# A two-layer graph network on one core: the first filter product from stacked fp32r parts, and a new order of all queues

## The chip, the cores and the metric

The kernel runs on one core of one Trainium2 chip. The metric is the device time of one execution in microseconds (us); lower is better. A core has a matrix engine (TensorE, in the profile PE, its weight loads PEld), VectorE (DVE), ScalarE (ACT), GpSimd (POOL) and SyncE (SP), which here issues all the DMAs. The engines run side by side and meet only in semaphores: each has a queue of its own that is worked off in order.

## The reference

There are 64 graphs of 128 nodes with 128 features. Cut to what matters:

```python
h = relu(layernorm(x))
# layer 0: a filter network on the edge weights e = A = adj
g  = exp(coeff * (e[..., None] - offsets) ** 2)        # 64 Gaussians of every edge
h1 = ssp(einsum('bijg,fg->bijf', g, W1) + b1)          # the "first product"
Wf = (einsum('bijf,gf->bijg', h1, W2) + b2) * A        # the "filters"
y  = einsum('bjf,bijf->bif', h @ Wa.T, Wf * A)         # the messages, summed
x  = x + ssp(y @ Wd1.T + bd1) @ Wd2.T + bd2
# layer 1: two steps of swish((adj @ h) @ W + b) on relu(layernorm(x))
x  = x + step(step(relu(layernorm(x))))
```

`ssp` is softplus minus log 2. `adj` is sparse, so the kernel lists the edges of a graph in T = 1280 slots (10 tiles of 128, `TILES`) and computes the filters of the listed edges alone.

## The kernel before

**Tiling.** A batch is one graph. The loop is a software pipeline of steps: step b expands batch b's edge list, while older batches are in later stages of it. Two batches make a pair, so an even and an odd step together are the period of the program. A `Batch` object carries the number; `b + -3` is three batches ago. `steps` runs NB + 8 = 72 steps.

**Inside a step.** A step has five sub-steps of two tiles (t = 0, 2, 4, 6, 8). In each TensorE does `expands(b, t)` (for each of two tiles a 128 x 128 one-hot `Q` times the parts of the node data in fp32r, 384 and 256 columns, into the PSUM tile `psT`), `filter_pair` (batch b-3: hidden values times `W2T`, fp32) and `scatter_pair` (batch b-3 or b-4: messages times `Wsc` into `psY`). ScalarE copies what was expanded to SBUF (`chunk_copies(b, t + 1)`, tile `KG`, line 950), VectorE then makes the weights of the edges and their values (`list_edges`: `Wsc` and, summed, the column `eT`) and the messages (`message`). Everything else stands in gaps between these, in an order written out by hand: `even_step` and `odd_step` of each engine. An expand waits for the edge lists of four tiles before (semaphore `w_d`), since `psT` has four banks.

**The path of the edge values.** The column form `eT` [128 x 10] of batch m is to become a row that all of 64 Gaussians read. In step m+1 TensorE transposes `eT` (`edge_rows`, line 401, into a part of the bank `psX`), ScalarE copies the row to `erow` (line 962), SyncE stores it to DRAM (line 302, 5 KB) and, when it has landed (semaphore `e_out`), reads it back twice broadcast over 64 partitions each (`eb`, line 308): partitions 0 to 63 hold the even tiles' edges, 64 to 127 the odd tiles'. ScalarE squares (`squares(m)`, line 967, at the end of step m+1) and takes the exponential (`gaussians`, line 955, in step m+2 behind its first copy) into `gau`, which holds both batches of the pair.

**The first product.** In the steps m+2 `first_product` takes the pair's 10 column blocks in three visits, `VISITS = [(0, 4), (4, 7), (7, 10)]`: one in the even step (behind `filter_pair(b, 4)`) and two in the odd one. Each visit is one fp32 matmul for each half s, with 64 rows of `W1T` and 64 rows of `gau`, into `psX[:, s]`. ScalarE turns `psX` into hidden values in two operations (`hidden`: `ex`, line 899, and `hid`, line 904). `offsets` of the next pair uses the same bank `psX`.

**GpSimd** has, in an even step b, `mask(b+2)`, `deviations` of the second layernorm, `centred(b+4)` (the first layernorm), `split_adjacency(b+2)` and the result of a pair; in an odd step `split_features`, the second bias `rfb`, the input bias `xb` and the squared adjacency `adjQ`. **SyncE** has in step b the loads, the store of `eT`'s row for m = b-1, a wait for it, and the two broadcasts. A second block for inputs of another kind follows, which a flag read from memory skips here.

## Time and profile before

| | before |
|---|---|
| median of 3 runs | 779.18 us (777.05 to 779.79) |
| the profiled execution's own time | 780.13 us |
| its span in the profile | 778.4 us, granted TensorE clock 0.993 |
| busy TensorE (matmul) / weight loads | 757.0 us (97%) / 668.0 us (86%) |
| busy VectorE / ScalarE / GpSimd | 657.0 us (84%) / 646.1 us (83%) / 344.1 us (44%) |
| DMA | 40.68 MB, mean 52 GB/s, the queue's packets 17.0% of 16 engines |

The span lies 1.7 us under the time of the same execution. The profile is of one execution. The rows of the timeline give start and length of a merged group of instructions in microseconds from the span's start; the distance from one TensorE group's start to the next one's is what a group costs there, since the groups' ends overlap.

### The profile page before, as it was taken

How to read it: one execution, taken by the hardware profiler on the slowest of the kernel's cores; microseconds unless marked ns; L12 is line 12 of the kernel's file. 1: busy time of each engine (PE TensorE's matmuls, PEld its weight loads, DVE VectorE, ACT ScalarE, POOL GpSimd, SP SyncE). 2: the span in 40 equal slices, each digit the busy share in tenths (PEclk: the TensorE clock that was granted, in tenths of full speed). 3: DMA queues.
4: the chain of work that ended last, by engine and by line, in shares of the span. 5: the costliest groups of instructions: out<-in, count | busy, mean ns of one | idle time of the engine just before them, and what ended most of it. 6: DMA issues, size and time to landing. Idle time of an engine off the chain costs nothing.

```text
span 778.4 us, 20913 instructions
## 1 busy us (share of the span) xinstructions
PE 757.0 (97%) x5730; PEld 668.0 (86%) x5730; DVE 657.0 (84%) x2863; ACT 646.1 (83%) x1283; POOL 344.1 (44%) x611
## 2 busy tenths in 40 slices
PE   7799999999999999999999999999999999999995
PEld 7588888898898899889888988989888988998874
DVE  4678888889888889988888888889898888888762
ACT  2677898888889888888888988988888898889863
POOL 5724345534435554443554443455444345522211
PEclk9899999999999999999999999999999999999998
DMA  3112112112212202121210221121122121011200
GB/s 112 55 56 57 38 57 63 47 43 62 64 39 63 63 26 62 63 61 42 62 60 29 63 62 48 53 64 49 40 63 63 39 63 57 27 47 49 57 8 15
DMA packets 47026, 40.68 MB, mean 52 GB/s; under 512 B 4800, under 2 KB 38208, under 8 KB 46912
## 3 DMA queue, kind: packets, MB, share of 16 engines
q1 hardware_dynamic: 46912, 39.35, 17.0%
q8 instruction: 49, 0.80, 0.4%
q14 instruction: 65, 0.53, 0.2%
HBM read 34.81 MB, written 4.52 MB: 51 GB/s over the span
## 4 chain that ended last, share of the span: by engine, by line
PE 93%; ACT 2%; DVE 2%; issue 1%; DMA 1%; POOL 0%; SPq 0%; DVEq 0%; ACTq 0%; POOLq 0%
PE psT L333 43%; PE psY L333 22%; PE psM L333 14%; PE psX L333 11%; PE psX L401 1%; PE psM L418 1%; PE psM L429 1%; DMA eb<-edge_values 0%; DVE msg L647 0%; DMA cst<-in_packed 0%; ACT KG L950 0%; DVE Wsc L639 0%; DVE zs L681 0%; ACT zln L930 0%; ACT hid L904 0%
## 5 line engine op out<-in xcount | busy, mean ns | idle before, releaser
L333 PE MATMUL psT<-parts,Q 128*128 128x384 f32 (+1 forms) x1280 | 266.8, 331 | 6.4 <-DVE Wsc L639 5.4
L950 ACT ACTIVATE KG<-psT 128x512 f32<-128x512 f32 x320 | 188.8, 590 | 67.2 <-PE psT L333 62.7
L639 DVE SCALAR_TENSOR_TENSOR Wsc<-KG,cst,psT 128x128 f32<-128x128 f32 x640 | 195.8, 344 | 29.8 <-ACT KG L950 22.6
L333 PEld LDWEIGHTS psT<-parts,Q 128*128 128x128 f32 x1280 | 191.7, 191 | 11.4 <-DVE Wsc L639 4.0
L333 PE MATMUL psY<-Wsc,msg 128*128 128x128 f32 x1280 | 198.3, 278 | 0.0
L647 DVE SCALAR_TENSOR_TENSOR msg<-psT,eT,KG 128x128 f32<-128x128 f32 x640 | 194.4, 345 | 1.7 <-PE psY L333 1.4
L333 PE MATMUL psT<-wT,hid 128*128 128x128 f32 x1280 | 194.8, 275 | 0.2 <-DVE msg L647 0.2
L333 PEld LDWEIGHTS psY<-Wsc,msg 128*128 128x128 f32 x1280 | 168.2, 192 | 18.1 <-issue 16.3
L333 PEld LDWEIGHTS psT<-wT,hid 128*128 128x128 f32 x1280 | 171.8, 191 | 2.7 <-issue 0.9
L1103 POOL TENSOR_SCALAR tt<-mv 128x2 f32<-128x2 f32 x32 | 7.5, 233 | 276.8 <-DVE mv L629 276.8
L899 ACT ACTIVATE ex<-psX,cst 128x768 f32<-128x768 f32 (+1 forms) x96 | 92.5, 963 | 4.5 <-PE psX L333 4.4
L904 ACT ACTIVATE hid<-ex,half_c 128x768 f32<-128x768 f32 (+1 forms) x96 | 95.8, 998 | 0.0
L333 PE MATMUL psX<-gau,wT 64*128 64x384 f32 (+1 forms) x384 | 95.4, 574 | 0.2 <-issue 0.2
L665 DVE TENSOR_SCALAR Q<-Qdist,oo 128x1280 fp32r<-128x1280 uint16 x64 | 60.8, 949 | 0.0
L1177 POOL TENSOR_TENSOR rfb<-rf,row_bc 128x256 f32<-128x256 f32 x32 | 28.9, 904 | 67.7 <-PE psY L333 67.7
L1122 POOL TENSOR_SCALAR h<-xin,tt 128x128 f32<-128x128 f32 x64 | 53.7, 844 | 3.3 <-PE psM L575 3.3
L967 ACT ACTIVATE dsq<-eb,cst 128x640 f32<-128x640 f32 x64 | 53.3, 832 | 1.1 <-DMA eb<-edge_values 1.1
L639 DVE DVE_READ_ACCUMULATOR Wsc<-KG,cst,psT 128x1 f32 x640 | 53.2, 83 | 0.0
L955 ACT ACTIVATE gau<-dsq 128x640 f32<-128x640 f32 x64 | 47.1, 736 | 0.0
L685 DVE SCALAR_TENSOR_TENSOR zsig<-zs,zln 128x256 f32<-128x256 f32 x64 | 32.7, 511 | 11.5 <-ACT zln L930 11.4
L333 PEld LDWEIGHTS psX<-gau,wT 64*128 64x128 f32 x384 | 29.1, 186 | 14.2 <-issue 6.6
L333 PE MATMUL psM<-cst,hnT 128*128 128x128 f32 x256 | 39.4, 276 | 1.4 <-DVE x L740 0.8
(102 smaller groups left out, 1167.3 us busy)
## 6 DMA issues: line engine op xcount, KB each, us to landing
eb<-edge_values SPq DMA_DIRECT2D x128, 160.0 KB, 3.1
adjin<-in_adj SPq DMA_DIRECT2D x32, 128.0 KB, 3.1
xin<-in_x SPq DMA_DIRECT2D x32, 128.0 KB, 3.0
xpost<-in_x SPq DMA_DIRECT2D x32, 128.0 KB, 2.9
out<-res SPq DMA_DIRECT2D x32, 128.0 KB, 2.9
edge_values<-erow SPq DMA_DIRECT2D x64, 5.0 KB
iota<-in_slots SPq DMA_DIRECT2D x1, 320.0 KB, 5.2
cst<-in_packed SPq DMA_DIRECT2D x1, 320.0 KB, 5.9
```

The lines of the kernel that those rows point to most:

```text
L333: return nc.tensor.matmul(o, a, b, start=start, stop=stop)
L639: v.scalar_tensor_tensor(Wsc[b.p4][:, t * P:(t + 1) * P], KG[b.p4][:, t, 0, :], tcol[:, t:t + 1], psT[:, bank(b, t), 1, :], ALU.is_equal, ...
L647: v.scalar_tensor_tensor(msg[:, u % 5, :], psT[:, bank(b, t), 3, :], eT[e.p4][:, e_column(u):e_column(u) + 1], KG[e.p4][:, u, 1, :], ALU.m ...
L665: v.tensor_scalar(Q[m.p2][:, :], Qdist[:, :].bitcast(U16), begin, end, ALU.add, ALU.is_lt)\
L685: v.scalar_tensor_tensor(zsig[:, :, :], zs[:, :, :], 0.0, zln[:, :, :], ALU.min, ALU.subtract)\
L899: a(ex[:, :, 0:(stop - start) * P], psX[:, :, 0:(stop - start) * P], ACT.Exp, bias=b1c)\
L904: a(hid[:, :, start * P:stop * P], ex[:, :, 0:(stop - start) * P], ACT.Ln, bias=half_c[:, :], scale=0.5).then_inc(S["hid_d"], 1)
L950: a(KG[b.p4][:, t - 1:t + 1, :, :], psT[:, k:k + 2, 0:3:2, :], ACT.Copy).then_inc(S["gc_d"], 1)
L955: a(gau[:, f.p2, :], dsq[:, :], ACT.Exp, scale=COEFF).then_inc(S["gau_d"], 1)
L967: a(dsq[:, :], eb[m.p2][:, :], ACT.Square, bias=neg_off).then_inc(S["dsq_d"], 1)
L1122: g.tensor_scalar(h1[:, k, :], xin[f.pp][:, k, :], tt1[:, 1, k:k + 1], 0.0, ALU.add, ALU.max)\
L1177: g.tensor_tensor(rfb[r.pp][:, :, :], rf[r.pp][:, :, :], b2_bc, ALU.mult)\
```

## The change

- **Numbers.** `gaussians` now writes a tile `gau` of one batch. GpSimd splits it (`split_gaussians`): five casts of 128 columns to fp32r (`gau_hi`) and five subtractions (`gau_lo`). It reads `gau` with a step of five elements (20 bytes), since the edge values now come in another order. W1 is split once in the same way into `W1hl`.
- **Stacking.** SyncE copies the parts with four DMAs of [64 x 640] in a batch (`stack`) to `gstack`, whose rows 0 to 63 are the high and 64 to 127 the low parts, for each half s and each batch of the pair.
- **First product.** Four visits, `VISITS = [(0, 3), (3, 5), (5, 8), (8, 10)]`, two for each batch of a pair and all of 128 rows in fp32r; each visit has four matmuls (high and low part of W1, for each s). The first visit of a step stands behind `filter_pair(b, 6)`, the second behind `scatter_pair(b, 8)`; they wait for all four copies of the batch.
- **Edge values.** The transpose on TensorE and the copy `erow` are gone. SyncE stores `eT` itself (256 runs of 20 bytes) as soon as `w_d` says that batch b-1 is listed.
- **SyncE's order** in step b: store of `eT` of m = b-1; the two copies of the high parts of f = b-2, behind GpSimd's casts; the wait for the store; the two broadcasts of m; the two copies of the low parts of f, behind GpSimd's subtractions; the output's store.
- **Orders.** `squares(m)` stands before the copy of t = 7 instead of at the end of the step, `gaussians(m)` right behind that copy, one step earlier than before. GpSimd begins each step with `split_gaussians`. The adjacency's copy, the statistics, `owners` and `distances` move on VectorE. `rfb` and `adjQ` have three buffers. `LAG` is 0 and changes nothing.
- **End.** There are NB + 10 steps, and SyncE's wait for the output stores moves from the end of the main block behind the reading of the flag.

```diff
-        gau = sb("gau", [P, 2, HALF])
+        gau = sb("gau", [P, HALF])
+        gau_hi = sb("gau_hi", [P, HALF], F32R)
+        gau_lo = sb("gau_lo", [P, HALF], F32R)
+        gstack = sb("gstack", [P, 2, 2, HALF], F32R)
+        W1hl = sb("W1hl", [P, 2, P], F32R)
...
-        VISITS = [(0, 4), (4, 7), (7, 10)]
+        VISITS = [(0, 3), (3, 5), (5, 8), (8, 10)]
...
+            def stack(f, part, src, ready):
+
+                sp.wait_ge(S[ready], TILES // 2 * (f.n + 1))
+                wait(sp, S["x_d"], 8 * f.pair - (0 if f.p2 else 4))
+                for s in range(2):
+                    sp.dma_start(gstack[part * NG:(part + 1) * NG, s, f.p2, :].bitcast(F32),
+                                 src[s * NG:(s + 1) * NG, :].bitcast(F32)).then_inc(S[f"gs_in{f.p2}"], 16)
...
-                    sp.wait_ge(S["erow_d"], m.n + 1)
-                    sp.dma_start(e_dram[bass.ds(m.n, 1)].rearrange("b t p -> (b t) p"), erow[m.p2][:, :])\
-                      .then_inc(S["e_out"], 16)
+                    sp.wait_ge(S["w_d"], TILES * (m.n + 1))
+                    sp.dma_start(e_dram[bass.ds(m.n, 1)].rearrange("b s p i -> (b p) s i"),
+                                 eT[m.p4][:, :].rearrange("p (s i) -> p s i", s=2)).then_inc(S["e_out"], 16)
+                f = b + -2
+                if f.within(NB):
+                    stack(f, 0, gau_hi, "ghi_d")
+                if m.within(NB):
                     sp.wait_ge(S["e_out"], 16 * m.n + 16)
...
+                if f.within(NB):
+                    stack(f, 1, gau_lo, "glo_d")
...
-            def first_product(b, c, k):
+            def first_product(c, k, offs):
...
-                for s in range(2):
-                    last = mm(psX[:, s, 0:(stop - start) * P], W1T[s * NG:(s + 1) * NG, :],
-                              flat[s * NG:(s + 1) * NG, start * P:stop * P])
-                    last.then_inc(S["x_d"], 1)
+                pe.wait_ge(S[f"gs_in{k // 2}"], 64 * c + 64)
+                pe.wait_ge(S["oo_d"], min(offs, NB // 2))
+                wait(pe, S["ex_d"], 4 * c + k)
+                for w in range(2):
+                    for s in range(2):
+                        flat = gstack[:, s, :, :].rearrange("p g n -> p (g n)")
+                        last = mm(psX[:, s, 0:(stop - start) * P], W1hl[:, w, :],
+                                  flat[:, start * P:stop * P], w == 0, w == 1)
+                        if w == 1:
+                            last.then_inc(S["x_d"], 1)
...
+            def split_gaussians(f):
...
+                pool.wait_ge(S["gau_d"], f.n + 1)
+                if f.n:
+                    before = f + -1
+                    pool.wait_ge(S[f"gs_in{before.p2}"], 64 * before.pair + 64)
+                by_tile = gau[:, :].rearrange("p (q i) -> p i q", q=P)
+                hi, lo = (k[:, :].rearrange("p (i q) -> p i q", q=P) for k in (gau_hi, gau_lo))
+                blocks = TILES // 2
+                for i in range(blocks):
+                    g.tensor_copy(hi[:, i, :], by_tile[:, i, :]).then_inc(S["ghi_d"], 1)
+                for i in range(blocks):
+                    pool.wait_ge(S["ghi_d"], blocks * f.n + i + 1)
+                    g.tensor_tensor(lo[:, i, :], by_tile[:, i, :], hi[:, i, :], ALU.subtract)\
+                     .then_inc(S["glo_d"], 1)
```

## Rows read from the trace of the kernel before

**Rows 1.** Windows, one pair of steps: length, busy PE, PEld, DVE, ACT, POOL, clock, DMA.
```profile
399.64:422.53 22.89, 22.89 (x176) 20.29 (x174) 20.31 (x91) 20.02 (x41) 10.76 (x19) 1.00 0.17 53
```

**Rows 2.** Timeline, TensorE, an odd and an even step (start, length, instructions).
```profile
399.64 0.83 PE L333 MATMUL psT<-parts,Q 128*128 128x384 f32 x4
...
402.72 0.27 PE L401 MATMUL psX<-cst,eT 128*10 128x128 f32 x1
402.83 0.38 PE L429 MATMUL psM<-cst,h 128*128 128x128 f32 x2
...
403.41 0.83 PE L333 MATMUL psT<-parts,Q 128*128 128x384 f32 x4
404.18 0.92 PE L333 MATMUL psX<-gau,wT 64*128 64x384 f32 x4
405.02 0.70 PE L333 MATMUL psM<-yT,wT 128*128 128x256 f32 x2
...
406.59 0.84 PE L333 MATMUL psT<-parts,Q 128*128 128x384 f32 x4
...
411.66 0.83 PE L333 MATMUL psT<-parts,Q 128*128 128x384 f32 x4
...
417.04 1.13 PE L333 MATMUL psX<-gau,wT 64*128 64x512 f32 x4
418.10 0.49 PE L333 MATMUL psY<-adjQ,rfb 128*128 128x128 f32 x2
...
422.16 0.61 PE L333 MATMUL psY<-Wsc,msg 128*128 128x128 f32 x4
422.53 0.83 PE L333 MATMUL psT<-parts,Q 128*128 128x384 f32 x4
423.20 0.61 PE L333 MATMUL psT<-wT,hid 128*128 128x128 f32 x4
423.64 0.61 PE L333 MATMUL psM<-cst,hnT 128*128 128x128 f32 x4
```

**Rows 3.** Groups by form, ScalarE: the first operation of a visit, by its size.
```profile
L899 ACT ACTIVATE ex<-psX,cst 128x768 f32<-128x768 f32 x64 | 57.3, 895 | 2.5 <-PE psX L333 2.4
L899 ACT ACTIVATE ex<-psX,cst 128x1024 f32<-128x1024 f32 x32 | 35.2, 1100 | 2.0 <-PE psX L333 2.0
```

**Rows 4.** Instructions of four tiles on GpSimd: ns min/median/max, first and last start.
```profile
L1184 POOL TENSOR_TENSOR xb<-xpost,row_bc x64: 446/452/700, 62.3 to 753.3; 128x128 f32<-128x128 f32 x64
...
L1094 POOL CAST parts<-adjT x32: 392/554/1005, 8.9 to 692.9; 128x256 fp32r<-128x256 f32 x32
L1096 POOL TENSOR_TENSOR parts<-adjT,parts x32: 727/735/742, 9.7 to 693.4; 128x256 fp32r<-128x256 f32 x32
...
L1122 POOL TENSOR_SCALAR h<-xin,tt x64: 712/722/1273, 6.7 to 670.2; 128x128 f32<-128x128 f32 x64
```

**Rows 5.** Timeline, GpSimd, the even step from 411.66.
```profile
415.85 0.23 POOL L1103 TENSOR_SCALAR tt<-mv 128x2 f32<-128x2 f32 x1 [8.64 <-DVE mv L629]
...
417.39 0.23 POOL L1117 TENSOR_SCALAR tt<-mv 128x2 f32<-128x2 f32 x1
...
420.41 0.55 POOL L1094 CAST parts<-adjT 128x256 fp32r<-128x256 f32 x1
```

**Rows 6.** Timeline, VectorE, the same step.
```profile
418.38 0.42 DVE L697 COPY adjT<-psM 128x256 f32<-128x256 f32 x1
```

**Rows 7.** Timeline, SyncE's DMA issues, the odd step from 399.64.
```profile
403.32 0.31 SPq L302 DMA_DIRECT2D edge_values<-erow  x1
404.57 1.09 SPq L308 DMA_DIRECT2D eb<-edge_values  x2
```

**Rows 8.** DMA issues of the page: KB each, median us from issue to landing.
```profile
eb<-edge_values SPq DMA_DIRECT2D x128, 160.0 KB, 3.1
```

**Rows 9.** Timeline, SyncE, the last output's store.
```profile
774.56 0.37 SPq L314 DMA_DIRECT2D out<-res  x1
```

**Rows 10.** Waits of SyncE: total us, times, longest.
```profile
SPq L328 <- DMA out<-res: 1.4, 1, 1.4
```

326 lines of the change are left out of this document (159 added, 167 removed).

## The prediction

> **What bounds the kernel now.** I read a window over one pair of steps first, since the program repeats in pairs: TensorE is busy for all of the pair's 22.89 us, VectorE for 20.3, ScalarE for 20.0, GpSimd for 10.8 [rows 1]. So TensorE's queue sets the end, the others stand 2.5 us and more behind it, and GpSimd has room. Then the timeline of TensorE gives what each group costs, from start to start, and where it stands in its step: the odd step begins at 399.64, the even one at 411.66, the next odd one at 422.53, so they last 12.02 and 10.87 us [rows 2]. The reader should see two things: the groups follow without gaps, and the first product costs more than its own length. Then GpSimd's and VectorE's timelines of the even step [rows 5, 6] and SyncE's of the odd one [rows 7] give the times at which the parts of the new chain can be ready.
>
> **TensorE: what goes and what comes.** A visit of three blocks costs 0.84 us (404.18 to 405.02), and the expand ahead of it takes 0.77 us (403.41 to 404.18) instead of the 0.67 of another (422.53 to 423.20) [rows 2]; I put the 0.10 to the visit: 0.94. The one of four blocks costs 1.06 (417.04 to 418.10) and, with the same 0.10, 1.16. A pair has two and one: 3.04 us. A transpose of `eT` costs 0.11 (402.72 to 402.83), two of them 0.22. In all 3.26 us go.
>
> The new visits are fp32r matmuls over 128 rows, as the expands are. An expand group moves 2 x (384 + 256) = 1280 columns in 0.67 us, while the scatter ahead of it takes 0.37 (422.16 to 422.53) instead of an fp32 group's 0.44 (423.20 to 423.64), so its own price is 0.59 or 0.46 ns a column. A pair's four visits have 10 blocks x 128 columns x 2 halves x 2 parts of W1 = 5120 columns: 2.36 us. TensorE thus gains 3.26 - 2.36 = 0.90 us a pair, if nothing waits. The price could lie between 0.42 (the slope that would leave nothing for the switch) and 0.52 ns (the whole 0.67), which makes the gain 0.6 to 1.1 us.
>
> New positions. In the odd step the expand of t = 6 begins 6.95 us in (406.59); without the visit ahead of it and the transpose 5.90; then an expand (0.59) and a filter group (0.44): the odd batch's first visit is due 6.95 us into the step. In the even step the scatter of t = 4 begins 6.44 us in (418.10), without visit and transpose 5.17; with that scatter (0.7), an expand, the ranks (0.2) and a filter group some 7.1 us. The even step shrinks to 10.87 - 1.16 - 0.11 + 2.36/2 = 10.8 us.
>
> **GpSimd.** It gets ten operations a batch of 128 columns; none is in the trace. A subtraction: `xb`, 128 columns and two inputs, takes 0.452 us, a 256-column subtraction 0.735 [rows 4], so 0.17 is fixed. A cast: the 256-column one takes 0.392 at best, with the same fixed part 0.28 for 128 columns. The reads have a step of 20 bytes, which no row shows, and share ports with VectorE's work (the cast's median is 0.554, its longest 1.005). I take 0.30 and 0.50, so 4.0 us for a batch; the bounds are 0.20 (half the cast) and 0.45 from below, 0.55 (the 256-column median) and 0.72 (the dearest operation of 128 columns, `h`) from above: 3.25 to 6.35 us. GpSimd's busy time a pair grows from 10.8 to 18.8 us of some 22. That is no bound by itself; its order is.
>
> The Trainium skill, GPSIMD Engine Reference, section on performance pitfalls for Q7 kernels, says that a read whose step is over 8 bytes costs about 2.9 instead of 1.9 cycles an element. By that an operation of 128 columns takes an estimated 0.11 us longer and the batch 1.1 us; no row shows it yet.
>
> In the even step GpSimd waits for VectorE's statistics until 4.2 us in (415.85) [rows 5]; the new order puts 0.5 to 0.9 us of VectorE work ahead of them. Those operations take 1.54 us (to 417.39), so to about 6.5. `split_adjacency` now comes next and needs `adjT`, which VectorE copies at 6.72 to 7.14 us in [rows 6]; the new order has it right behind the second lists, so between 6.3 and 7.0. Cast and subtraction take 1.3, `centred` 3.0 (417.39 to 420.41), the pair's result 0.74 (as the other 256-column operation): GpSimd leaves the even step 11.4 to 12.2 us after its start, take 11.8. That is 1.0 us into the odd step (0.6 to 1.4). **There `split_gaussians` of the odd batch begins**, not at the end of the exponential, which is done earlier.
>
> **SyncE and the DMAs.** Two issues take 1.09 us, a landing 3.1 us from its issue [rows 7, 8], so the second of two copies of 160 KB lands 0.55 + 3.1 = 3.65 us after GpSimd's last subtraction (3.5 to 3.75; the output's and inputs' loads of 128 KB take as long). A batch moves 640 KB more. In the odd step the low parts land at 1.0 + 4.0 + 3.65 = 8.65 us. The visit is due at 6.95: **TensorE waits 1.7 us**, and behind it stand the scatter and all later expands, for which ScalarE and VectorE then wait.
>
> For the even step `gau` is ready 1 to 1.5 us before it starts and GpSimd is free, so the subtractions end 2.5 to 3 us in. SyncE decides there: the lists of the batch before end 1.0 to 1.4 us in, the store issues (0.3), two high copies (1.1), two broadcasts (1.1), the first low copy (0.55), and 3.1 us later the second has landed: 7.2 to 7.6, against 7.1. The store takes 1.25 us from issue to the next issue behind its wait (403.32 to 404.57) [rows 7] and lies behind the high copies' issues. So 0.1 to 0.5 us of wait. It is not added: it lengthens the even step behind `adjT`, so GpSimd is free that much earlier in the odd one. The sum of both waits is set by the odd chain, 1.7 us a pair.
>
> What is queued behind SyncE's new waits: the wait for the casts holds the broadcast, to 3.6 us into the odd step; it lands near 7.4, where `squares` stands ahead of the copy of t = 7. ScalarE stops there for about a microsecond, and then the lists; the wait of TensorE covers it, as the next expands need those lists only in the next step.
>
> **Other engines.** ScalarE: `ex` takes 895 ns for 768 columns and 1100 for 1024 [rows 3], so 0.28 fixed; a fourth visit adds that twice, and the copies of the row (0.26 each) go: nothing net, at most +0.5 us in 22, hidden under TensorE. VectorE loses nothing; GpSimd's reads may hold its two-input operations for some 0.1 us each, under 1 us in a pair, hidden as long as the pair is over 21.5 us. The third buffers and `e_out` for `et_d` release earlier than needed: nothing.
>
> **Ends.** Behind the last expands the steps are shorter and the same chain of edge values, splits and copies is bare in two steps: 7.2 against 4.8 us in the first, less than 1 us in the second: +3 us. At the very end the store is issued at 774.56 [rows 9], SyncE waits 1.4 us for it behind the 0.37 of its issue [rows 10], and the span ends 2.0 us later at 778.4 with the flag's reading. The latter now runs beside the store: -1.5 us (0 to -2).
>
> **The sum.** Pair: 22.89 - 0.90 + 1.7 = 23.69 us, +0.80. Thirty pairs (steps 4 to 64): +24 us. With +3 and -1.5: +25.5 on the profiled execution's 780.13 is 805.6. That execution lies 0.95 us over the median of the runs, so **804 us** (+3.2%). The wait of a pair from the near bounds: 0.6 + 3.25 + 3.5 - 6.95 = 0.4 us, which gives 765; from the far ones 1.4 + 6.35 + 3.75 - 6.95 = 4.55, which gives 890. Break-even is a wait of 0.85 us. A measurement can tell from no change about 0.5%, that is 4 us.
>
> **Rivals.**
> 1. *The chain is early enough* (faster). If GpSimd gets through the even step near 11 us and its operations cost 0.25 and 0.45, the wait falls under 0.7 us. With no wait at all the pair takes 22.0 us: 780.13 - 27 + 1.5 - 0.95 = 754. For it: GpSimd's even tail in this trace holds operations drawn out by VectorE (`h` 722 at the median, 1273 at most [rows 4]), which move apart in the new order; against it: the 4.0 us of splits and 3.65 of copies stand in any case, and 6.95 us is all there is. Chance 0.27, 754 to 775.
> 2. *The two cancel*: a wait of 0.7 to 1.0 us, 775 to 783. Chance 0.12.
> 3. *The strided reads cost more*: at 0.40 and 0.60 us an operation the batch's splits take 5.0 us, the wait is 2.7 us, and the time 834, with GpSimd some 85% busy. Chance 0.12, over 825. (This is what the rule of the Trainium skill's GPSIMD Engine Reference on steps over 8 bytes comes to.)
> 4. *The new matmuls don't run in one pass*: at the fp32 group's 0.44 us for 512 column passes, 0.87 ns, 5120 columns cost 4.45 us, the pair +1.2 us before any wait, and the time is 818 or more. The expands, of the same type, speak against it [rows 2]. Chance 0.02.
> 5. *My forecast*, a wait of 1.0 to 2.4 us a pair: 784 to 825. Chance 0.47.
>
> Faster by over 0.5% is rival 1: 0.27. Within 0.5%: 0.12. Slower: 0.12 + 0.02 + 0.47 = 0.61. The range, 757 to 836, reaches over rivals 1 and 2 and to the strided reads' first price; for slower alone it would be 785 to 836.
>
> **What the profile after would show.** TensorE's busy time falls by about 28 us, visits of fp32r at 0.7 (three blocks) and 0.5 us (two), and none of line 401. TensorE's idle time ahead of `psX` is 40 to 60 us in total, released by the DMA into `gstack`, longer in odd steps. GpSimd is near 600 us busy, its casts 0.3, its subtractions 0.5 us; it starts the odd split 1 us into the step. SyncE waits for `glo`, and `squares` waits for `eb`. If TensorE's wait ahead of `psX` is under 0.7 us a pair, the forecast is wrong, and the term to look at is GpSimd's leaving of the even step or the price of a split.

## The result and the profile after

| | before | after |
|---|---|---|
| median | 779.48 us (777.05 to 780.52, 4 runs) | 879.93 us (870.77 to 882.24, 4 runs) |
| the profiled execution's own time | 780.13 us | 881.71 us |
| its span, granted clock | 778.4 us, 0.993 | 879.7 us, 0.97 |

The kernel after takes 1.128 times as long, with a 95% interval of 1.1228 to 1.1332. It is slower by 100 us, where 25 were forecast. The direction was right, the size was not. Two runs of later kernels are in the slow state and left out of their medians and ratios, one of v3 (1837.17 us) and one of v8 (863.77 us, which is the one that was profiled).

The page's first part shows that only GpSimd has much more to do (623.7 us instead of 344.1). TensorE is busy for about as long as before, and it, VectorE and ScalarE stand idle for longer.

```profile
PE 759.8 (86%) x5794; PEld 722.3 (82%) x5794; DVE 657.7 (75%) x2863; ACT 665.0 (76%) x1283; POOL 623.7 (71%) x1253
```

The window over one pair (columns as in [rows 1]) says the same of the steady loop. TensorE no longer fills the pair, and the DMA engines' share went from 0.17 to 0.40.

```profile
403.04:428.59 25.55, 22.46 (x176) 21.49 (x175) 20.06 (x90) 20.74 (x41) 19.98 (x42) 1.00 0.40 100
```

This pair takes 25.55 us. The mean of 29 pairs, from first visit to first visit of the even steps, is 25.70, and 22.78 before. The first visit to the first product stands at 37.9 us (32.4 before), the last at 845.8 (743.4 before): 5.5 of the 101.3 us of span were lost ahead of the loop, 96.9 in it, and 1.1 won behind it.

Where the loop lost them stands in the waits (us in total, times, longest). The waits for copies into `gstack` are new, and the others have grown; this is the first one's row before:

```profile
DVE Wsc L639 <- ACT KG L950: 22.6, 48, 2.7
```

And after:

```profile
DVE Wsc L644 <- ACT KG L951: 124.6, 93, 3.7
PEld psX L348 <- DMA gstack<-gau_lo: 96.5, 61, 4.5
...
ACT dsq L961 <- DMA eb<-edge_values: 27.5, 30, 3.6
...
SPq L314 <- DVE Wsc L644: 441.3, 64, 9.8
SPq L324 <- DMA edge_values<-eT: 28.4, 39, 1.6
...
SPq L297 <- POOL gau_hi L1156: 6.1, 8, 3.9
SPq L297 <- POOL gau_lo L1159: 1.2, 1, 1.2
```

TensorE's weight loads wait 96.5 us for the copies of the low parts, in 61 of 64 steps. The wait of VectorE for ScalarE's copy is, I take it, its echo: the expands behind the visit are late. The last two rows are the telling ones. SyncE, which issues the low copies, waits for GpSimd's casts in 8 steps and for its subtractions in one. So GpSimd is in time, and the lateness arises in SyncE's queue and behind its issues.

The timeline of TensorE, the visits of one pair (steps begin at 403.04 and 415.53):

```profile
411.51 0.97 PE L348 MATMUL psX<-gstack,W1hl 128*128 128x384 f32 x4 [0.98 <-DMA gstack<-gau_lo]
412.32 0.61 PE L348 MATMUL psY<-Wsc,msg 128*128 128x128 f32 x4
...
414.61 0.72 PE L348 MATMUL psX<-gstack,W1hl 128*128 128x256 f32 x4
415.17 0.60 PE L348 MATMUL psM<-adjT,hs 128*128 128x128 f32 x4
...
422.21 0.66 PE L348 MATMUL psT<-wT,hid 128*128 128x128 f32 x4
424.94 0.96 PE L348 MATMUL psX<-gstack,W1hl 128*128 128x384 f32 x4 [2.07 <-DMA gstack<-gau_lo]
```

From start to start a visit of three blocks costs 0.81 us and one of two blocks 0.56. The even step's first visit comes 9.41 us into its step, behind a filter group of 0.44 that began at 422.21. Without the wait it would begin 7.1 us in.

The timeline of SyncE's issues for the same two steps, the counterpart of [rows 7]:

```profile
403.65 0.36 SPq L314 DMA_DIRECT2D edge_values<-eT  x1
404.11 1.11 SPq L297 DMA_DIRECT2D gstack<-gau_hi  x2
406.31 1.10 SPq L324 DMA_DIRECT2D eb<-edge_values  x2
407.51 1.18 SPq L297 DMA_DIRECT2D gstack<-gau_lo  x2
...
416.56 0.37 SPq L314 DMA_DIRECT2D edge_values<-eT  x1
417.03 1.11 SPq L297 DMA_DIRECT2D gstack<-gau_hi  x2
418.23 1.18 SPq L324 DMA_DIRECT2D eb<-edge_values  x2
419.51 1.18 SPq L297 DMA_DIRECT2D gstack<-gau_lo  x2
420.74 0.59 SPq L331 DMA_DIRECT2D out<-res  x1
421.37 1.29 SPq L308 DMA_DIRECT2D xpost<-in_x  x1
```

And GpSimd's splits there:

```profile
401.40 2.47 POOL L1156 CAST gau_hi<-gau 128x128 fp32r<-128x128 f32 x5
403.83 2.44 POOL L1159 TENSOR_TENSOR gau_lo<-gau,gau_hi 128x128 fp32r<-128x128 f32 x5
414.11 1.87 POOL L1156 CAST gau_hi<-gau 128x128 fp32r<-128x128 f32 x5 [4.43 <-ACT gau L956]
415.94 2.44 POOL L1159 TENSOR_TENSOR gau_lo<-gau,gau_hi 128x128 fp32r<-128x128 f32 x5
```

The reader should see both chains in this.

- *Odd step.* The subtractions end at 406.27, 3.2 us in. The low copies are issued at 407.51, 4.5 us in, because SyncE stood at the store: the broadcasts' issue follows the store's by 2.66 us (403.65 to 406.31), and the high copies' issues fill only 1.1 of it. The second low copy, issued at about 408.1, lands 3.3 us later.
- *Even step.* The subtractions end at 418.38, the low copies are issued from 419.51 (4.0 in), the second at about 420.1, and the visit starts at 424.94. That landing took some 4.8 us: high copies, broadcasts, low copies, the output and a load, 1.28 MB, are under way together.

The DMA issues of the page (KB each, median us from issue to landing), of which [rows 8] had the first:

```profile
eb<-edge_values SPq DMA_DIRECT2D x128, 160.0 KB, 3.4
gstack<-gau_hi SPq DMA_DIRECT2D x128, 160.0 KB, 2.6
gstack<-gau_lo SPq DMA_DIRECT2D x128, 160.0 KB, 3.5
...
edge_values<-eT SPq DMA_DIRECT2D x64, 5.0 KB, 2.0
```

The medians hide how far single landings spread. The DMA view of the even step shown, 416.5 to 425.5 (busy tenths of the 16 engines in 40 slices; the rest as above), has a late one:

```profile
DMA  0000600699999959559999899999666764100000
...
DMA packets 1298, 1.28 MB, mean 142 GB/s; under 512 B 400, under 2 KB 912, under 8 KB 1296
...
gstack<-gau_lo SPq DMA_DIRECT2D x2, 160.0 KB, 4.3
```

This pair is one of the later ones. Over 29 steps of each kind the second low copy lands 3.8 us after its issue in the even steps (2.8 to 4.8) and 4.0 us in the odd ones (3.4 to 5.0). It is issued 5.1 and 4.6 us into the step, and the broadcasts' issue follows the store's by 2.1 to 2.2 us in both.

A second, smaller loss is TensorE's clock. It is at its upper level in the pair shown, but not in the next one, where a long wait stands ahead of a visit. Three windows (columns as in [rows 1]):

```profile
449.00:451.00 2.00, 0.15 (x2) 0.00 (x0) 1.73 (x9) 1.46 (x3) 1.92 (x5) 1.00 0.86 201
451.00:456.00 5.00, 4.97 (x26) 4.97 (x27) 2.10 (x7) 2.10 (x4) 5.00 (x10) 0.66 0.02 6
456.00:461.00 5.00, 4.96 (x40) 4.54 (x39) 3.49 (x15) 4.36 (x11) 4.78 (x10) 1.00 0.49 119
```

After 2 us of almost no work the clock is at its lower level (1.2 GHz) for 3.4 us; 0.66 is the mean over the window. The records of the granted clock show nine such stretches in the loop, eight of 3.4 us and one of 6.8, 34 us in all. At half speed that is an estimated 17 us of work not done. Before, the clock is at its upper level in the whole loop.

### The profile page after: what moved, and what is told of

Its sections match the earlier page's. It is cut to its first block, busy times and chain, and to the rows that moved or that the text cites. A ratio compares the mean times of both kernels' runs of the same rounds, so it can differ in the third digit from the quotient of the medians.

```text
span 879.7 us, 22031 instructions
## 1 busy us (share of the span) xinstructions
PE 759.8 (86%) x5794; PEld 722.3 (82%) x5794; DVE 657.7 (75%) x2863; ACT 665.0 (76%) x1283; POOL 623.7 (71%) x1253
## 2 busy tenths in 40 slices
DMA packets 83643, 82.72 MB, mean 94 GB/s; under 512 B 25664, under 2 KB 58432, under 8 KB 83520
## 4 chain that ended last, share of the span: by engine, by line
DMA 37%; PE 20%; SPq 15%; issue 12%; ACT 6%; POOL 6%; DVE 3%; DVEq 0%; ACTq 0%; POOLq 0%
DMA gstack<-gau_lo 26%; DMA edge_values<-eT 10%; SPq L324 8%; PE psT L348 7%; PE psX L348 7%; SPq L297 6%; ACT KG L951 4%; PE psM L348 3%; PE psY L348 3%; DVE Wsc L644 2%; POOL gau_hi L1156 1%; POOL gau_lo L1159 1%; ACT rf L976 1%; SPq L314 1%; POOL rs L1120 1%
## 5 line engine op out<-in xcount | busy, mean ns | idle before, releaser
L1156 POOL CAST gau_hi<-gau 128x128 fp32r<-128x128 f32 x320 | 134.2, 466 | 175.3 <-ACT gau L956 173.1
L348 PE MATMUL psT<-wT,hid 128*128 128x128 f32 x1280 | 204.2, 283 | 1.6 <-ACT hid L907 0.3
L348 PE MATMUL psX<-gstack,W1hl 128*128 128x384 f32 (+1 forms) x512 | 111.5, 341 | 89.2 <-DMA gstack<-gau_lo 84.9
L348 PEld LDWEIGHTS psY<-Wsc,msg 128*128 128x128 f32 x1280 | 176.8, 196 | 0.0
L348 PEld LDWEIGHTS psX<-gstack,W1hl 128*128 128x128 f32 x512 | 78.3, 194 | 101.5 <-DMA gstack<-gau_lo 96.5
L1159 POOL TENSOR_TENSOR gau_lo<-gau,gau_hi 128x128 fp32r<-128x128 f32 x320 | 157.5, 529 | 0.0
L902 ACT ACTIVATE ex<-psX,cst 128x768 f32<-128x768 f32 (+1 forms) x128 | 101.4, 792 | 27.5 <-PE psX L348 26.7
L907 ACT ACTIVATE hid<-ex,half_c 128x768 f32<-128x768 f32 (+1 forms) x128 | 105.8, 826 | 0.1
L961 ACT ACTIVATE dsq<-eb,cst 128x640 f32<-128x640 f32 x64 | 52.6, 822 | 28.2 <-DMA eb<-edge_values 27.5
L670 DVE TENSOR_SCALAR Q<-Qdist,oo 128x1280 fp32r<-128x1280 uint16 x64 | 69.8, 1090 | 0.1
L686 DVE TENSOR_TENSOR zs<-psM,row_bc 128x256 f32<-128x256 f32 x64 | 26.7, 418 | 25.3 <-PE psM L348 25.3
```

The costliest lines, as they stand in the source:

```text
L348: return nc.tensor.matmul(o, a, b, start=start, stop=stop)
L670: v.tensor_scalar(Q[m.p2][:, :], Qdist[:, :].bitcast(U16), begin, end, ALU.add, ALU.is_lt)\
L902: a(ex[:, :, 0:(stop - start) * P], psX[:, :, 0:(stop - start) * P], ACT.Exp, bias=b1c)\
L907: a(hid[:, :, start * P:stop * P], ex[:, :, 0:(stop - start) * P], ACT.Ln, bias=half_c[:, :], scale=0.5).then_inc(S["hid_d"], 1)
L961: a(dsq[:, :], eb[m.p2][:, :], ACT.Square, bias=neg_off).then_inc(S["dsq_d"], 1)
L1156: g.tensor_copy(hi[:, i, :], by_tile[:, i, :]).then_inc(S["ghi_d"], 1)
```

## The experiments

Two theories stood against each other at first. Theory G is the forecast's: GpSimd's chain makes the low parts late. Theory T: the transfers do, by their place in SyncE's queue and by their landing, whoever makes the data. The expectations of e1 to e4 and of v2 call it theory D; those of e5 and e6 part it into T, the bytes under way, and I, SyncE's queue. Runs of one set share the runs of the kernel before; those medians lie between 777.28 and 778.01 us. "Pair" is the mean over 29 pairs.

### Taking parts out of the change

**e1_no_copies**: none of the copies into `gstack`; TensorE multiplies a constant there.

```diff
-                if f.within(NB):
-                    stack(f, 0, gau_hi, "ghi_d")
...
-                pe.wait_ge(S[f"gs_in{k // 2}"], 64 * c + 64)
+                pe.wait_ge(S["glo_d"], TILES // 2 * (2 * c + k // 2 + 1))
```

> The kernel after, without the four copies of a batch to gstack: the first product reads a constant tile, so this part of the result is left out, but its matmuls still wait for GpSimd's subtractions. Theory D (the copies and what they queue behind set the wait): TensorE no longer waits ahead of psX, since the subtractions end 2.8 us into the even and 3.2 us into the odd step and the visit is due at 7.0; the pair takes 22.0 us and the kernel 755 to 768 us. Theory G (GpSimd's order and its splits set it, as predicted, with the copies' 3.65 us only added): the same here. Theory X (something else, such as the banks of psX or ScalarE's new order, holds the steps): over 800 us. This run gives what the new matmuls are worth without the chain behind them.

794.64 us, ratio 1.0213 (1.018 to 1.0246), pair 22.99. The copies and what waits for them carry 85 us. The time lies between the two ranges expected. 17 us more than before remain, although the work on TensorE is shorter: there is a second loss.

**e2_no_splits**: GpSimd does not split; the copies, whose parts are now constants, wait for `gau` alone.

```diff
-                sp.wait_ge(S[ready], TILES // 2 * (f.n + 1))
+                sp.wait_ge(S["gau_d"], f.n + 1)
```

> The kernel after, without GpSimd's ten split operations of a batch: the copies take constant tiles as soon as ScalarE has the exponential, so the Gaussians are left out of the result, and all of the DMA traffic stays. Theory G (predicted: the odd step's wait is GpSimd's late start plus 4 to 5 us of splits plus 3.65 of copies): without the splits the wait falls under 0.3 us a pair and the time to 755 to 775 us. Theory D (the order on SyncE: lists' end, the store's 2 to 2.7 us, broadcasts, low copies, and landings of 3.3 to 4.8 us): the low copies are issued as late as before, the wait stays near 3 us a pair, and the time stays over 850 us.

885.28 us, ratio 1.1377 (1.1309 to 1.1446), pair 25.71. TensorE's weight loads still wait 103.6 us for the low copies. With GpSimd's part of the chain gone altogether, nothing is won. Theory G falls as the account of the kernel after.

**e3_low_first**: the low copies are issued ahead of the wait for the store.

```diff
+                if f.within(NB):
+                    stack(f, 1, gau_lo, "glo_d")
                 if m.within(NB):
                     sp.wait_ge(S["e_out"], 16 * m.n + 16)
...
-                if f.within(NB):
-                    stack(f, 1, gau_lo, "glo_d")
```

> The kernel after with one change on SyncE: the two low copies are issued ahead of the wait for the store and of the broadcasts. Theory D: the low copies leave 1.5 to 2 us earlier in the even step (418.3 instead of 419.5, the subtractions end at 418.35) and 1 us earlier in the odd one (406.3 instead of 407.5) and share the DMA engines with less, so TensorE's wait falls by 1.5 to 2.5 us a pair; the broadcasts land later, and squares, ahead of the copy of t = 7, becomes the next wait: 800 to 850 us. Theory G: the subtractions' end sets the wait, so nothing is won: 870 to 890 us.

907.95 us, ratio 1.1669 (1.1629 to 1.1709), pair 26.65, outside both ranges expected. The waits moved over: those for the copies fell to 26.1 us, and the broadcasts now stand behind them. The squares' wait for `eb` rose from 27.5 to the first of these rows, and through the late `squares`, ahead of the copy of t = 7 in ScalarE's queue, TensorE waits for `ex` ahead of its second visits:

```profile
ACT dsq L961 <- DMA eb<-edge_values: 117.6, 50, 4.6
...
PE psX L348 <- ACT ex L902: 62.4, 49, 2.2
```

In this order GpSimd does come to stand on the path. The late Gaussians reach it late, and the chain that ended last is for 43% its own, 28% in the splits alone:

```profile
POOL 43%; issue 18%; DMA 16%; ACT 9%; SPq 7%; PE 5%; DVE 1%; ACTq 0%; POOLq 0%; DVEq 0%
```

So GpSimd has little to spare, although in the order of the change it is not what is waited for.

**e4_contiguous**: GpSimd reads `gau` without a step (so the edges come in the wrong order).

```diff
-                by_tile = gau[:, :].rearrange("p (q i) -> p i q", q=P)
+                by_tile = gau[:, :].rearrange("p (i q) -> p i q", q=P)
```

> The kernel after with GpSimd reading gau in contiguous runs of 128 (the columns are then in a wrong order, so the filters belong to other edges). A cast falls from 0.42 to 0.29 us (the cast of W1 to fp32r, 128 columns, takes 0.291) and a subtraction from 0.52 to 0.45 (xb), a batch by 1.0 us. Theory G: TensorE's wait falls by 1.0 us or more a pair: 845 to 855 us. Theory D: SyncE issues the low copies behind the broadcasts all the same: 870 to 885 us.

888.75 us, ratio 1.1422 (1.1341 to 1.1503), pair 25.87: nothing is won (theory G expected 845 to 855 us; the time is even above the 885 us of the other branch). The groups by form, first after, then e4, price the step:

```profile
L1159 POOL TENSOR_TENSOR gau_lo<-gau,gau_hi 128x128 fp32r<-128x128 f32 x320 | 157.5, 529 | 0.0
L1156 POOL CAST gau_hi<-gau 128x128 fp32r<-128x128 f32 x320 | 134.2, 466 | 175.3 <-ACT gau L956 173.1 <-DMA gstack<-gau_lo 2.1
```

```profile
L1159 POOL TENSOR_TENSOR gau_lo<-gau,gau_hi 128x128 fp32r<-128x128 f32 x320 | 137.9, 463 | 0.0
L1156 POOL CAST gau_hi<-gau 128x128 fp32r<-128x128 f32 x320 | 94.2, 337 | 206.4 <-ACT gau L956 204.4 <-DMA gstack<-gau_lo 2.0
```

**e5_half_copies**: the same number of copies with half of the columns (so half of the operand keeps a constant).

```diff
-                    sp.dma_start(gstack[part * NG:(part + 1) * NG, s, f.p2, :].bitcast(F32),
-                                 src[s * NG:(s + 1) * NG, :].bitcast(F32))
+                    sp.dma_start(gstack[part * NG:(part + 1) * NG, s, f.p2, 0:HALF // 2].bitcast(F32),
+                                 src[s * NG:(s + 1) * NG, 0:HALF // 2].bitcast(F32))
```

> The kernel after with each copy to gstack cut to 320 of its 640 columns; the other half of gstack keeps a constant, so this half of the Gaussians is left out. The number of DMA issues, their order and their waits are the same. Without copies a pair took 22.99 us, with all of them 25.7. Theory T (the time on the DMA engines, where low copies, broadcasts and the output's store run together, makes the landings late): bytes and so landings fall, the wait ahead of psX falls by half or more, 825 to 850 us. Theory I (SyncE's queue: each issue 0.55 us, behind the store's landing): the low copies leave as late as before and land only some 0.5 us earlier, 860 to 875 us.

819.22 us, ratio 1.0527 (1.0489 to 1.0565), pair 23.78. The low copies land after 2.8 us instead of 3.5, and the weight loads' wait for them is 45.5 us instead of 96.5. Half of the bytes is 61 of the 85 us, more than either branch expected: the landing counts for more than the number of issues. Part of it is the clock. It is at its lower level for 3.4 us of the loop instead of 34, an estimated 15 us of the 61.

**e6_earlier_values**: the broadcasts read what was stored a step earlier, so SyncE need not wait for the store just issued (and the Gaussians are of another batch).

```diff
-                    sp.wait_ge(S["e_out"], 16 * m.n + 16)
+                    old = m.n - 1 if m.n else 0
+                    sp.wait_ge(S["e_out"], 16 * old + 16)
...
-                        src = e_dram[bass.ds(m.n, 1), s].rearrange("b p i -> b (p i)")
+                        src = e_dram[bass.ds(old, 1), s].rearrange("b p i -> b (p i)")
```

> The kernel after with the broadcasts reading the edge values of one batch before, whose store landed a step ago; the store itself stays, only nothing waits for it (the filters then belong to another batch's edges). Theory I: the store's landing (2.0 us in the median) no longer holds SyncE's queue, broadcasts and low copies leave about 1.2 us earlier in each step, so TensorE's wait falls by about 2 us a pair: 800 to 830 us. Theory T: the same bytes meet on the DMA engines a little earlier: 840 to 870 us.

855.78 us, ratio 1.0997 (1.0942 to 1.1052), pair 24.83. The wait for the store, with two broadcasts and two copies queued behind it, carries 24 us, of which an estimated 8 are the clock (17 us of the loop at the lower level instead of 34). The time is in the range of branch T and not in that of I: as the high copies' issues fill most of that wait, the broadcasts leave 0.2 to 0.4 us earlier behind the store and not 1.2. e5 and e6 each show a half of theory T, the bytes being the larger. The two were not run together.

**e8_before_and_copies**: the other way round, the traffic put on the kernel before. Four copies of 160 KB a batch, at the change's places in SyncE's queue, from and to memory that nothing else waits for.

```diff
+                def more(part):
+                    for s in range(2):
+                        sp.dma_start(unread[part * NG:(part + 1) * NG, s, m.p2, :], row_bc[s * NG:(s + 1) * NG, :])\
+                          .then_inc(S["more"], 16)
```

> The kernel before, with four extra transfers of 160 KB a batch issued on SyncE's queue at the places where the change issues its copies; nothing reads what they bring. Theory T (the transfers' landing is late, and what matters is who waits for it): nobody waits, so the time stays within 777 to 786 us, while the DMA's share rises by half or more and the broadcast's landing grows from 3.1 us to 3.4 us or more. Rival (the traffic itself slows the engines' work, whoever waits): the time rises by 10 us or more with no wait for a transfer in the chain.

779.06 us, ratio 1.0012 (0.9993 to 1.003), with 82.66 MB moved as after (82.72). The copies' landings are as late, and the broadcasts' grew from 3.1 to 3.3 us, where 3.4 or more was expected:

```profile
unread<-row_bc SPq DMA_DIRECT2D x256, 160.0 KB, 3.4
eb<-edge_values SPq DMA_DIRECT2D x128, 160.0 KB, 3.3
```

The same traffic costs nothing if nobody stands waiting for its end. The loss after is therefore waiting for landings, which the traffic makes later (e5). It is not that the traffic disturbs the engines.

### Where the gain on TensorE went

**e7_squares_later**: e1 with the squares of both steps behind the copy of t = 7.

```diff
-                if m.within(NB):
-                    squares(m)
                 chunk_copies(b, 7)
                 if m.within(NB):
+                    squares(m)
                     gaussians(m)
```

> The kernel of e1 (no copies into the stacked operand; so half of its rows are not refreshed) with the squares of both steps put behind the step's first Gaussian instructions as late as before the change. In e1 the pair took 22.99 us against 22.0 to 22.1 without waits, and ScalarE's squares waited 22.9 us in all for the broadcast. If the new orders' early place of the squares is what eats the last microsecond of a pair, the pair falls to 22.1 to 22.6 us and the time to 762 to 780 us. If the loss is elsewhere (DVE's waits for ScalarE's eviction), the pair stays at 22.9 to 23.1 us and the time at 790 to 798 us.

794.13 us, ratio 1.02 (1.0148 to 1.0252). Most pairs take 22.76 us, one in four 23.97, the mean 23.05. The squares' wait for the broadcast fell from 22.9 to 3.3 us, and the time stayed. The place of the squares is not the second loss.

**e9_no_stack_at_all**: e1 without GpSimd's splits as well. What is left of the change is its orders, its direct store and its visits on constants.

```diff
-                for i in range(blocks):
-                    g.tensor_copy(hi[:, i, :], by_tile[:, i, :]).then_inc(S["ghi_d"], 1)
```

> The kernel of e1 (no copies) without GpSimd's splits either: the first product multiplies constants, so the kernel leaves out what the stacked operand holds. If GpSimd's ten instructions a batch (3.5 us longer queue ahead of its deviations, slower DVE operations beside it) hold the period at 22.76 to 22.99 us, the pair falls to 22.0 to 22.2 us and the time to 755 to 768 us. If the new orders or the direct store hold it, the pair stays within 0.2 us of e1's and the time at 785 to 796 us.

782.8 us, ratio 1.0067 (1.0041 to 1.0093), pair 22.64. This fits neither expectation: the splits are worth 12 us (e1 to e9), and with them gone as well the time is still that of before. Its pairs vary from 22.12 to 23.86. The page's chain, by engine and by line, shows what they run into:

```profile
PE 48%; issue 15%; DMA 13%; DVE 12%; ACT 7%; POOL 2%; SPq 1%; DVEq 0%; ACTq 0%; POOLq 0%
PE psT L335 24%; PE psY L335 10%; PE psM L335 9%; DMA eb<-edge_values 8%; PE psX L335 5%; DMA edge_values<-eT 4%; DVE msg L641 3%; DVE Wsc L633 3%; DVE Q L659 2%; ACT ex L891 1%; ACT rf L964 1%; SPq L313 1%; ACT KG L940 1%; DVE Qdist L651 1%; DVE bn L619 1%
```

Before, the share of TensorE in the chain was 93%. Under the new orders 12% of it are the broadcast (8%) and the store of `eT` (4%): the path of the edge values, a step earlier than it used to be, is itself on the path that sets the end.

**v1_direct_store** and **v4_direct_write** put only the direct store into the kernel before. The order by tiles is made where the squares read (v1) or where the Gaussians are written (v4).

```diff
-                a(dsq[:, :], eb[m.p2][:, :], ACT.Square, bias=neg_off).then_inc(S["dsq_d"], 1)
+                a(dsq[:, :].rearrange("p (i q) -> p i q", q=P), eb[m.p2][:, :].rearrange("p (q i) -> p i q", q=P),
+                  ACT.Square, bias=neg_off).then_inc(S["dsq_d"], 1)
```

> The kernel before with one part of the change: eT is stored as it is (256 runs of 20 bytes), without TensorE's transpose and ScalarE's row copy; ScalarE's squares read the broadcast with a step of five elements and write in the old order. Everything else is as before, the first product in fp32 too. TensorE saves 0.11 us a step, 0.22 us a pair (rows 2), 7 us in all, if the broadcasts come in time, which SyncE issues up to 2 us earlier: 770 to 774 us. If the store of small runs or the strided read of squares costs as much: 777 to 785.

> The kernel of v1 (before, with the store of the values awaited and the planes read straight from it) with the order by tiles made where the Gaussians are written. v1 ran 800.7 us, 23 us over before, with squares at 1.44 to 1.54 us. Theory S: squares at 0.83 us, the store's wait alone is left, and the time is 770 to 783 us, so the new store by itself costs nothing. Rival: the write costs what the read did, the Gaussians take 1.5 us, and the time stays at 797 to 803 us.

v1: 800.68 us, ratio 1.0298 (1.0275 to 1.0322). v4: 776.98 us, ratio 0.998 (0.9967 to 0.9993). The step costs ScalarE the same on either side, which the expectation for v4 did not allow together with its time. The instructions of v1's tile (ns min/median/max) and the groups of v4:

```profile
L941 ACT ACTIVATE dsq<-eb,cst x64: 1442/1492/1542, 26.3 to 757.5; 128x640 f32<-128x640 f32 x64
L936 ACT ACTIVATE gau<-dsq x64: 723/747/802, 28.8 to 759.0; 128x640 f32<-128x640 f32 x64
```

```profile
L936 ACT ACTIVATE gau<-dsq 128x640 f32<-128x640 f32 x64 | 86.6, 1352 | 0.0
L942 ACT ACTIVATE dsq<-eb,cst 128x640 f32<-128x640 f32 x64 | 53.2, 832 | 0.0
```

The two sums, 2.24 and 2.18 us a batch, are nearly the same, and the times lie 24 us apart. In v1 the 0.66 us stand in the squares at the end of the step, ahead of the next step's first copy; in v4 they stand behind that copy. VectorE's wait for ScalarE's copies, 51.1 us in v1 and 30.2 in v4, fits this; no run moved the squares alone. The new store by itself therefore costs nothing, and v4 is the fastest kernel of this study, by 0.2%, which is less than what a single comparison could tell.

### Versions that try to keep the gain

**v2_high_copies** (orders of the change): only the high parts are copied; GpSimd writes the low parts in place, in four subtractions of 64 rows; the squares read in steps. **v3_order_on_write**: v2 with the step in the Gaussians' write. **v5_matmul_steps**: v2 with the step in TensorE's read of its moving operand.

```diff
+                g.tensor_copy(gau_hi[:, :], gau[:, :]).then_inc(S["ghi_d"], 1)
...
+                        g.tensor_tensor(gstack[rows, s, f.p2, cols], gau[rows, cols], gau_hi[rows, cols],
+                                        ALU.subtract).then_inc(S["glo_d"], 1)
```

> The kernel after with half the copies: only the high parts are moved (to the 64 rows that their half s does not stand on); GpSimd writes the low parts in place into gstack, in four operations of 64 rows x 320 columns, behind one cast of 640 columns. ScalarE's squares write in tile order, so GpSimd reads contiguously, and stand behind the copy of t = 7. SyncE has store, high copies, wait, broadcasts. Theory D (copies behind the broadcasts set the wait): nothing is copied behind the subtractions, TensorE's wait ahead of psX goes, a pair takes 22.0 to 22.6 us: 755 to 780 us. If GpSimd's time (as predicted) matters after all: over 800, with psX waiting for glo.

> The kernel of v2 (high parts copied, low parts written in place, direct store) with the order by tiles made where the Gaussians are written and not where the squares read. In v2 each square over 640 columns took 1.51 us because it read in steps of five elements, and ScalarE was the engine that the others waited for. Theory S (a stepped read costs ScalarE, a stepped write does not): the squares fall back to about 0.83 us, the Gaussians stay near 0.8 us, 1.4 us a pair or more come back, and the pair goes from 24.0 to 22.4 to 22.8 us: 775 to 790 us. Rival (a step costs ScalarE the same on the write side): the Gaussians take 1.5 us, the pair stays at 24.0 us and the time near 826 us.

> The kernel of v2 (high parts copied, low parts written in place, direct store, the change's orders) where neither ScalarE nor GpSimd reorders: the matmuls of the first product read their moving operand in steps of five elements. If ScalarE's 0.67 us a batch is what made v2 and v3 slow, and a stepped read costs TensorE nothing, the squares and the Gaussians fall to 0.83 and 0.73 us and the pair from 24.0 to 22.7 us, the period of the kernel without copies: 780 to 793 us. If a stepped read slows the matmul, the visits' moving rows take more than 0.33 us each, and each 0.1 us more on them is 1.6 us a pair. If the pair stays at 24.0 us with cheap squares, the new orders are the cause.

| | time, ratio (interval) | pair | what holds it |
|---|---|---|---|
| v2 | 826.22 us, 1.0621 (1.0601 to 1.064) | 24.00 | squares 1.51 us; TensorE waits for `hid` |
| v3 | 832.18 us, 1.0694 (1.0661 to 1.0726) | 24.23 | Gaussians 1.34 us, squares 0.82 |
| v5 | 816.74 us, 1.0512 (1.0494 to 1.0529) | 23.77 | TensorE busy 97% |

The last column is what the waits and groups of each show, not what a run isolated. No visit waits for a copy in any of them, and v2 is 54 us faster than the kernel after. The time of v2 is in its second branch (over 800 us), but without the wait for the low parts that this branch named. In v3 the rival came true: a stepped write costs ScalarE nearly what a stepped read does. In v5 ScalarE is cheap again (0.82 and 0.73 us), but TensorE pays. Its group by line (in v3 the same group has a mean of 330 ns):

```profile
L346 PE MATMUL psX<-gstack,W1hl 128*128 128x384 f32 (+1 forms) x512 | 176.8, 492 | 0.9 <-ACT ex L902 0.9
```

A matmul of 320 columns on average takes 492 ns instead of 330. From start to start the visits cost 1.43 and 0.96 us instead of 0.79 and 0.56, which is 2.1 us a pair. TensorE is busy for all of the time from 65 to 665 us, so its own work is the limit here. Without the steps an estimated 21.7 us a pair would be left of it.

**v6_before_stacked**: v2's stacking with the orders, the row store and the three visits of the kernel before, the Gaussians made a little earlier. **v7_before_stacked_late**: v6 with the odd step's first visit one filter pair later. **v8_row_store**: v2 with the row store of before.

```diff
+                if (b + -2).within(NB):
+                    split_gaussians(b + -2)
                 if q.within(NB):
                     mask(q)
```

> The kernel before with its own orders, its row store and its three visits; only the operand is stacked: the Gaussians are made at the end of the step before, GpSimd casts the high parts in one instruction of 640 columns and writes the low parts in place in four, the high parts are copied. If the orders of the change ate the gain, this one keeps it: the pair falls from 22.83 to about 22.0 us and the time to 750 to 762 us, less 0.2 to 0.5 us a pair if the odd visit 4.7 us into the step comes before its low parts. If GpSimd's 4.2 us a batch in front of its other work is what costs, TensorE or DVE wait for GpSimd's results and the time is 780 to 800 us.

> v6 with the odd step's first visit one filter pair later, behind the eviction of chunk 5. If v6 waits for its low parts at that visit, this is 0.5 us a pair or more faster than v6, 748 to 760 us; if it does not wait there, the two are within 0.5%.

> v2 with the row store of the kernel before (a transposition on TensorE, a copy on ScalarE, a store of 5 KB) in place of the direct store, so that no read is stepped anywhere. Squares at 0.83 us and a row copy of about 0.3 us: ScalarE is 0.4 us a batch shorter than in v2, TensorE 0.3 us longer. If ScalarE's steps are what v2, v3 and v5 paid for, the pair is 22.9 to 23.3 us and the time 783 to 800 us; a pair of 23.8 us or more says that something else in the new orders holds it.

v6: 958.92 us, ratio 1.2328 (1.2291 to 1.2366). v7: 922.33 us, ratio 1.1857 (1.1837 to 1.1877). v8: 854.22 us, ratio 1.0984 (1.0913 to 1.1055), pair 25.17. v6 and v7 missed; for v8 the second branch came true. The rows of v6 name two waits, both for GpSimd: the low parts at the early visits, and `deviations`, which stands behind the split.

```profile
PEld psX L346 <- POOL gstack L1181: 105.2, 60, 3.2
...
ACT hs L1007 <- POOL nm L1127: 92.6, 30, 3.8
```

So the old orders as tried here do not carry the stacking: its parts come too late for their visits. v7 is 37 us faster than v6, over the 0.5 us a pair that its expectation gave as the least difference. Its wait for the low parts is 54.0 us, and the one for `nm` (93.0 us) stays. In v8 the row comes later than the direct store does, the squares wait 66.9 us for `eb`, and 28 us are lost against v2: within the new orders the direct store is worth that much.

**e10_other_queue**: the change as it is, but with its four copies issued by GpSimd right behind the parts.

```diff
+                    g.dma_start(gstack[part * NG:(part + 1) * NG, s, f.p2, :].bitcast(F32),
+                                src[s * NG:(s + 1) * NG, :].bitcast(F32)).then_inc(S[f"gs_in{f.p2}"], 16)
```

> The kernel after with its four copies a batch issued by GpSimd right behind the parts they carry, and not by SyncE behind the store and the broadcasts. If SyncE's queue is the cause (the low parts issued 0.9 to 2 us after they are ready), the low parts land before both visits, the waits ahead of psX (100 us in all) mostly go, and the time is 790 to 810 us. If the traffic is the cause, landings stay at 3.5 us or more and the waits halve at best: 835 to 860 us. If issuing costs GpSimd 0.5 us or more a copy, its queue becomes the limit and the time is above 860 us.

955.61 us, ratio 1.2266 (1.2217 to 1.2315), pair 28.07. The third branch came true. An issue takes GpSimd over half a microsecond (529 ns for a low part):

```profile
L1133 POOL DMA_DIRECT2D gstack<-gau_hi x128 | 71.5, 560 | 25.1 <-POOL gau_hi L1151 18.3 <-issue 6.6
```

That is 2.2 us a batch; GpSimd is busy for 792.5 us, and 46% of the chain is its own. The low copies land after 3.6 us, no sooner than from SyncE, and TensorE's weight loads wait 113.0 us for them. This run does not separate queue and traffic, as GpSimd became the limit.

## Why the prediction was wrong

**What held.** TensorE's own work: visits of 0.81 and 0.56 us against 0.7 and 0.5 forecast, and about the 22.0 forecast for a pair without waits. (The lowest pairs of e9 are 22.12.) The visits' places: 7.1 us into the even step as forecast, 7.3 into the odd one against 6.95. The even step's splits end 2.8 us in, against 2.5 to 3. TensorE waits for the low parts, and that is the largest part of the loss. The end of the kernel gained 1.1 us against 1.5. But TensorE's busy time did not fall by 28 us (759.8 us against 757.0 before; of the 31 us over the forecast an estimated 17 are the lower clock), and its idle time ahead of `psX`, 84.9 us against 40 to 60, is longer in the even steps.

**The step that failed** is the one on the even step, in the words of the prediction: "So 0.1 to 0.5 us of wait. It is not added". Ahead of the even step's first visit TensorE loses 1.78 us a pair (start to start, mean of 30), and this is added to the odd one's loss. That is 1.23, not far from the 1.7 forecast, but not for the forecast's reason. The wait of a pair is thus 3.0 us where 1.7 were put in. The even step's second low copy was to land 7.2 to 7.6 us in and lands 8.9 us in, in the mean of 29 steps. Two terms were mis-sized:

- *The landing*, put at 3.1 us from [rows 8], the median of the broadcasts before. After, eight large transfers follow each other closely in an even step, and its second low copy takes 3.8 us in the mean (4.8 in the pair shown), the odd one's 4.0. e5 shows that half of the copies' bytes carries 61 us. I counted "640 KB more" and drew nothing from it.
- *SyncE's queue*, in which the second low copy was due for issue 4.1 to 4.5 us into the even step and goes out 5.1 us in. The largest part is the store, put at 1.25 us from [rows 7] (a row of 10 runs of 512 bytes) and so taken as hidden behind the high copies' issues. The change stores 256 runs of 20 bytes, which land after 2.0 us; the broadcasts leave 2.1 us behind it and not 1.4. e6 gives 24 us for the wait. In the odd step SyncE issues the low copies 4.0 us in, when GpSimd's subtractions have long been done (at 2.6).

The forecast of the odd step is right by luck: the low parts were to land 8.65 us in, behind subtractions that end 5.0 us in, and they land 8.6 us in by another path.

**GpSimd's chain**, which the forecast had as what sets the wait, is not what TensorE waits for. The split was mis-sized too: 466 and 529 ns instead of 0.30 and 0.50 us, so 5.0 us a batch instead of 4.0. And "There `split_gaussians` of the odd batch begins", 1.0 us into the step, was off by 2.6 us: in the pair shown it begins 1.6 us ahead of the step, since the wait in the even step gives GpSimd time. I had seen this give-back, and put the sum on the wrong side of it. What is held is not the odd chain but whichever transfer is late, in both steps. e2 takes GpSimd out and gains nothing.

**Rival 3** had the right price (5.0 us a batch) and the wrong mechanism; without the step nothing is won (e4). Of the step itself: the cast costs 129 ns more than contiguous (466 to 337), the subtraction 66 (529 to 463). The Trainium skill, GPSIMD Engine Reference, section on performance pitfalls for Q7 kernels, gives about 2.9 instead of 1.9 cycles an element for steps over 8 bytes. With the prediction's estimate of 0.11 us for 128 columns the trace agrees for the cast; for the subtraction it shows some 0.6 of it.

**What was missing.** Three terms were not in the sum. TensorE's clock fell to its lower level for 34 us of the loop, an estimated 17 us or 0.57 us a pair. With it the pair closes: 22.0 + 3.0 + 0.57 = 25.6, against 25.70 measured. The loop also starts 5.5 us later. And in these orders the gain itself does not come out. With no stacking work at all (e9) they run 782.8 us, where 27 us less than before were forecast. So even the rival "early enough", with no wait for a copy, would not have given 754 us. As the sum above closes without this loss, it seems to be taken up by the waits for the copies; no run shows that by itself. The bridge of the loop, from its first matmul on `psX` with Gaussians to its last: 711 us before, 713 in e9, 725 in e1 with the splits (+12), 808 after with the copies (+82).

**What stays open.** Which of the new orders' parts keeps e9 from 22.1 us in every pair was not isolated: not the squares' place (e7), not the direct store (v4). The chain puts the path of the edge values on it, but no run moved that path alone. That v5's TensorE would need only an estimated 21.7 us a pair without its steps says that the gain is there in TensorE's own work. And queue and traffic were told apart only by e5 and e6, each of which changes data, not by a free second queue.

## What to carry to other kernels

Price a new DMA chain by its landing among the transfers that will be under way with it, and by the shape of its runs, not by the median of a quieter kernel; then add every wait that stands in the same issuing queue. When a wait gives another engine time, recompute who is late next in both steps before summing. And test an order on its own (here with constants in place of the new operand) before counting the gain that it is to carry.

## What the runs showed of the hardware

- ScalarE pays for a step of five elements on either side: 640 columns take 1.49 us (read) and 1.35 (write) instead of 0.83 and 0.73.
- TensorE pays for it in a moving operand of fp32r: a visit of three blocks costs 1.43 us from start to start instead of 0.79.
- These two fit one rule. The Trainium skill, SBUF — State Buffer, section on the DMA port swizzle, has lines of 16 bytes in SBUF and a price for each access that crosses to a new one; with a step of 20 bytes every access does, and the traces agree: 1.0 ns more a column on ScalarE, 0.4 on TensorE (0.64 us over the 1536 columns of a visit). No run has a step within a line, so that side of the rule is not tested here.
- Within one program transfers of 160 KB over 64 partitions landed after 2.6 us (high parts, median) or 2.8 to 5.0 us (second low part, mean 3.8 in even and 4.0 in odd steps). With half of the bytes in each copy (e5) the median of the low parts is 2.8 instead of 3.5 us.
- A DMA issued by GpSimd occupies it for 0.53 to 0.56 us; on SyncE two issues take 1.1. The landing does not gain by it: 3.6 us for the low parts in e10, 3.5 after. The Trainium skill, DMA: Bandwidth & Descriptors, section "Issuing engines are not separate DMA queues", says that transfers of all of them run on the same 16 DMA engines and that another issuer saves only the issuing; the trace agrees in that the median landing is no sooner.
- In the loop of the kernel after, TensorE's clock is at its lower level in eight stretches of 3.4 us and one of 6.8, each behind a wait of TensorE of 1.9 to 4.3 us. Not every such wait has one: those of 2.1 us at 422.9 and of 2.7 us at 627.8 have none. Kernels with more waits have more of it: mean granted clock 0.993 before, 0.97 after, 0.951 in e10.
